# Expert numbers of a mixture-of-experts loop: packed words taken apart by shift and mask in place of two register loads per tile

**Profiler page.** How to read it: one execution, slowest core, us unless ns; L and a number is a source line. 1 busy time by engine, 2 the same in 40 slices (tenths; PEclk the granted TensorE clock), 3 DMA queues, 4 the chain that set the end, 5 groups by cost and what they waited for, 6 DMA issues and landing times. The chain is left out here.

```text
span 573.2 us, 12278 instructions
## 1 busy us (share of the span) xinstructions
PE 407.2 (71%) x3348; PEld 286.6 (50%) x3349; DVE 282.8 (49%) x818; ACT 213.6 (37%) x421; POOL 229.3 (40%) x281
## 2 busy tenths in 40 slices
PE   6776285776697795412877788887777777778880
PEld 2433254554364553312765666666666666566660
DVE  2688868888265888696222212232222222222220
ACT  1566455667656665550122212122211222222220
POOL 0454547564243443153243444444334433334331
PEclk9799659989796967555899989899999999999996
DMA  6788800112722116000022222212212222222211
GB/s 199 237 261 267 350 1 2 37 37 53 254 95 69 55 55 212 19 0 24 23 39 37 37 37 38 37 27 37 36 32 34 35 37 37 37 37 37 29 21 18
DMA packets 22584, 41.90 MB, mean 73 GB/s; under 512 B 3393, under 2 KB 17090, under 8 KB 21410
## 3 DMA queue, kind: packets, MB, share of 16 engines
q1 hardware_dynamic: 12770, 23.01, 12.1%
q0 software_dynamic: 7488, 10.23, 11.1%
q10 hardware_dynamic: 2304, 8.39, 4.6%
HBM read 29.95 MB, written 9.57 MB: 69 GB/s over the span
## 5 line engine op out<-in xcount | busy, mean ns | idle before, releaser
L640 PE MATMUL bank<-w_sb,x_sb 128*128 x312 | 120.0, 386 | 50.4 <-DVE x_sb L1289 22.5
L1296 DVE SCALAR_TENSOR_TENSOR x_sb<-bank,x_sb 128x512 f16<-128x512 f32 x78 | 54.0, 692 | 204.5 <-ACT x_sb L837 204.5
L837 ACT ACTIVATE x_sb<-bank 128x512 f16<-128x512 f32 x78 | 46.6, 597 | 241.2 <-PE bank L631 241.2
L629 PE MATMUL bank<-x_sb,w_sb 128*128 128x128 f16 x624 | 124.2, 223 | 0.4 <-issue 0.4
L631 PE MATMUL bank<-x_sb,w_sb 128*128 128x128 f16 x624 | 124.3, 223 | 0.0
L630 PE MATMUL bank<-x_sb,w_sb 128*128 128x128 f16 x624 | 124.0, 223 | 0.0
L945 POOL DMA_INDIRECT out<-x_sb,row_sb x39 | 62.1, 1592 | 126.2 <-DVE x_sb L1306 122.5
L641 PE MATMUL bank<-w_sb,x_sb 128*128 x312 | 85.9, 275 | 0.0
L629 PEld LDWEIGHTS bank<-x_sb,w_sb 128*128 x624 | 62.1, 100 | 38.1 <-issue 2.8
L630 PEld LDWEIGHTS bank<-x_sb,w_sb 128*128 x624 | 62.3, 100 | 3.6
L631 PEld LDWEIGHTS bank<-x_sb,w_sb 128*128 x624 | 62.2, 100 | 0.4
(11 more groups left out here) (168 smaller groups left out, 749.9 us busy)
## 6 DMA issues: line engine op xcount, KB each, us to landing
w_sb<-in_w ACTq DMA_DIRECT2D x16, 512.0 KB, 4.4
w_sb<-in_w SPq DMA_DIRECT2D x8, 1024.0 KB, 6.8
x_sb<-in_ctxT SPq DMA_DIRECT2D x16, 128.0 KB, 3.5
w_sb<-in_xq SPq DMA_DIRECT2D x4, 512.0 KB, 5.7
x_sb<-in_xr SPq DMA_DIRECT2D x1, 2048.0 KB, 8.0
w_sb<-w_sb SPq DMA_DIRECT2D x16, 128.0 KB, 2.4
out<-wkv_sb SPq DMA_DIRECT2D x16, 128.0 KB, 1.7
x_rows<-vgb_sb SPq DMA_DIRECT2D x16, 128.0 KB, 1.8
```

What stands on the lines that cost most here:

```text
L629: nc.tensor.matmul(dst, w_hi, g_hi, start=(c == 0), stop=False)
L640: nc.tensor.matmul(y_ps[par][:, :], h_hi, w[:, f * 2 * D:(f + 1) * 2 * D], start=(f == 0), stop=False)
L837: nc.scalar.activation(hT_sb[par][:, 0, half * 512:(half + 1) * 512], hT_ps[par][half][:, :], ACT.Relu).then_inc(hhi_done, 1)
L1296: nc.vector.scalar_tensor_tensor(hT_sb[par][:, 1, a:b], hT_ps[par][half][:, :], 0.0, hT_sb[par][:, 0, a:b], ALU.max, ALU.subtract).then_in ...
```

**Old kernel.**

| what | value |
|---|---|
| median of 3 runs | 574.58 us (572.96 to 574.9) |
| the profiled execution | 575.19 us, span 573.2 us |
| TensorE matmul busy | 407.2 us (71%) |
| VectorE / ScalarE / GpSimd busy | 282.8 / 213.6 / 229.3 us |
| mean granted TensorE clock | 0.878 of full speed |

**Computes.**

```python
gate_logits = jnp.einsum('bsd,ed->bse', x, gate_w)
top_v, top_i = jax.lax.top_k(gate_logits, TOP_K)          # TOP_K = 2
gates = jax.nn.softmax(top_v, axis=-1)
...
for e in range(NUM_EXPERTS):                              # 8
    h = jax.nn.relu(jnp.einsum('bsd,fd->bsf', x, w1[e]))  # D = 256, F = 1024
    y = jnp.einsum('bsf,df->bsd', h, w2[e])
    out = out + combine[..., e, None] * y
```

**Patch.** VectorE multiplies the expert numbers (0 to 7) of seven consecutive tiles by powers of eight and adds them up to one word; consecutive words share one tile, so that a word serves six steps with their look-ahead. TensorE loads the seven words into registers ahead of the loop, and each step shifts and masks the word. As the word is chosen when the program is built, TensorE's loop of 16 iterations becomes six loops of two or three iterations each, and the rest is unrolled. The other engines keep their loop.

```diff
+SPAN = 6
+WORDS = (ST + SPAN - 1) // SPAN
...
-        exp_f = carve(ST)
-        exp_i = carve(ST).bitcast(I32)
+        exp_f = carve(WORDS * SPAN + 1)
+        exp_part = picked[:, 0:WORDS, 0:SPAN + 1]
+        exp_word = gate_c[:, 0:WORDS]
+        exp_i = carve(WORDS).bitcast(I32)
...
-            def expert(j):
-
-                return pe.value_load(exp_i[0:1, col(j)], min_val=0, max_val=E - 1)
+            words = [pe.value_load(exp_i[0:1, w:w + 1], min_val=0, max_val=E ** (SPAN + 1) - 1) for w in range(WORDS)]
+
+            def expert(j, w):
+
+                return (words[w] >> ((j - w * SPAN) * 3)) & (E - 1)
...
-            def step4(j, par):
+            def step4(j, par, w):
 
                 if live(j + 2, ST):
                     rows_T(j + 2, par)
-                w2_of = pairs_of(E + expert(j))
+                w2_of = pairs_of(E + expert(j, w))
                 if live(j + 1, ST):
-                    w1_of = split(expert(j + 1))
+                    w1_of = split(expert(j + 1, w))
                     wait(pe, gT_done, j + 2)
...
-            pass4(pe, step4)
+
+            for w in range(WORDS):
+                first, end = w * SPAN, min((w + 1) * SPAN, ST)
+                if w == 0:
+                    step4(0, 0, 0)
+                    step4(1, 1, 0)
+                    first = 2
+                if end + 1 >= ST:
+                    for j in range(first, end):
+                        step4(j, j % 2, w)
+                else:
+                    with pe.Fori(first // 2, end // 2) as i:
+                        for u in range(2):
+                            step4(i * 2 + u, u, w)
...
-            chain(nc.vector.tensor_reduce(exp_f[:, :], exp_cmp[:, :, :], AX.X, ALU.add))
-            chain(ts(exp_f[:, :], exp_f[:, :], float(E - 1), None, ALU.min))
-            nc.vector.tensor_copy(exp_i[:, :], exp_f[:, :]).then_inc(exp_done, 1)
+            chain(nc.vector.memset(exp_f[:, ST:], 0.0))
+            chain(nc.vector.tensor_reduce(exp_f[:, 0:ST], exp_cmp[:, :, :], AX.X, ALU.add))
+            chain(ts(exp_f[:, 0:ST], exp_f[:, 0:ST], float(E - 1), None, ALU.min))
+
+            for i in range(SPAN + 1):
+                last = nc.vector.tensor_scalar(exp_part[:, :, i], exp_f[:, i:i + (WORDS - 1) * SPAN + 1:SPAN], float(E ** i), None, ALU.mult)
+            chain(last)
+            chain(nc.vector.tensor_reduce(exp_word[:, :], exp_part[:, :, :], AX.X, ALU.add))
+            nc.vector.tensor_copy(exp_i[:, :], exp_word[:, :]).then_inc(exp_done, 1)
```

More of the change, by code:

```diff
@@ L659, in _ @@
             rows_T(1, 1)
-            w1_of = split(expert(0))
+            w1_of = split(expert(0, 0))
             wait(pe, gT_done, 1)
@@ L1275, in _ @@
                                                  ALU.mult, ALU.mult))
-            chain(tt(exp_cmp[:, :, :], exp_f[:, :].unsqueeze(2).to_broadcast([P, ST, E]),
+            chain(tt(exp_cmp[:, :, :], exp_f[:, 0:ST].unsqueeze(2).to_broadcast([P, ST, E]),
                      const("iota_e").unsqueeze(1).to_broadcast([P, ST, E]), ALU.is_equal))
```

**Predicted.** The prediction took TensorE to set the expert loop's time, with a per-tile pause mostly from two register loads. It summed 574.6 - 35 (loop saving) + 1 (packing) = 540.6 us and predicted 540 us, range 527 to 562, chance 0.84 faster.

**Outcome.** Faster: a run takes 6.3% less time than it did.

The changed kernel takes 538.72 us (median of 4 runs, 535.79 to 539.43) against 574.74 us before (4 runs): a ratio of 0.9368, 95% interval 0.9334 to 0.9402, so 36.0 us less. The profiled execution has a span of 534.0 us.

What follows compares the result with a forecast made beforehand.

Steps and rivals of the forecast that it cites:

- The pause is mostly the two serial loads: Before the first second-layer matmul: TensorE's idle 50.4 us over 39 tiles, 1.29 us each, is mostly two serial expert-number loads.
- The matmuls follow one another without a pause except once per tile: In the expert loop: TensorE sets the time, pausing only before each tile's first second-layer matmul, 1.29 us each.
- The pause is a true wait for VectorE: Rival at the per-tile pause: TensorE really waits for VectorE, so time stays near 575 us; chance 0.06 within 0.3%.
- Seven loads ahead of the loop are mostly hidden behind the wait for the first gathered rows: Ahead of the loop: TensorE waits up to 5.1 us for gathered rows, which should hide most of the seven loads.
- VectorE's packing costs perhaps 1 us: Ahead of the loop: VectorE's nine small packing operations add perhaps 1 us.
- Shift, mask and addresses cost 0.4 us per tile, so 0.9 us are saved: In each tile: arithmetic for two experts remains, allowed 0.4 us, leaving a saving of 0.9 us x 39 = 35 us.
- The arithmetic might be redone at every matmul, or the short loops might stall on their code: Rival in TensorE's loop: either costs 0.4 us more than the loads per tile, ending about 590 us; chance 0.10 slower.
- GpSimd has room: In the expert loop: GpSimd, next in line, waits 3.3 us per tile, so a 0.9 us shorter tile doesn't make it limiting.

**Why the prediction was right.**

The main cause: two register loads per tile, and the four bounds checks that come with them, held TensorE for most of the 1.29 us per tile in which it stood still, and the change takes them out of the loop. In the trace before the change the 78 loads take 28 us of TensorE's instruction stream and their checks 22 us; the shifts and masks after it take 12 us. With the six new loops kept but the loads left in, the kernel took 579.8 us; with shift and mask in their place 538.7 us, 1.05 us per tile, some 3 us in all of it by a lower clock in the first of the two.

- *The pause is mostly the two serial loads.* The place and the sum were right, the reason was half the story. The prediction named no checks. With both loads kept and only the checks taken out the kernel fell from 574.6 to 558.0 us, 0.43 us per tile net of the masks put in; with one load, taking its two checks out gave 11.9 us, 0.31 us per tile. One load more lengthened the pause by 0.33 to 0.34 us, and going from two unchecked loads to one gave 558.0 - 547.0 = 11.0 us, 0.28 us per tile net of a shift. So two loads are some 0.6 to 0.7 us and four checks some 0.4 to 0.6 us; the trace before the change has 0.72 and 0.57 us from start to start. "Serial" held: neither loads nor checks hid one another.
- *The matmuls follow one another without a pause except once per tile.* So it looked in TensorE's busy time, and it was not the whole: taking the 1.29 us off the 7.40 us tile leaves 6.11 us, but with one register kept for all tiles a tile took 5.50 us. The sum did not need this step.
- *The pause is a true wait for VectorE* (the side on which nothing moves). It fell: the profile put 22.5 us of the pause down to a VectorE copy, but it shrank with each load or check taken out, while the semaphores waited for stayed the same, and with no load and no arithmetic it was gone and the kernel took 505.6 us. The copy that the profile names is not the one waited for: TensorE went on at 419.07 us in one tile, and the copy of that step began at 419.19 us.
- *Seven loads ahead of the loop are mostly hidden behind the wait for the first gathered rows.* They were, but not with much to spare: with their checks they filled TensorE's stream from 262.04 to 266.79 us, and the first transposes began at 266.80 us, right behind them; by the 1.84 us from the gather's end to its transposes, which three other gathers show, their rows were there at about 266.2 us (an estimate). The transposes of the second tile then waited for their own rows, until 268.18 us. From the last group of matmuls ahead of the loop (those that work out each slot's row, L605) to the first first-layer matmul it took 268.58 - 259.04 = 9.54 us, against 271.57 - 261.86 = 9.71 us before.
- *VectorE's packing costs perhaps 1 us.* It was less. The slots' rows were ready for the gather 264.19 - 261.86 = 2.33 us after those matmuls began before, and 261.76 - 259.04 = 2.72 us after the change, 0.4 us later. The second tile's transposes came 0.4 us later by it, but the load that used to follow them was gone, so that the first layer began no later.
- *Shift, mask and addresses cost 0.4 us per tile, so 0.9 us are saved.* Two tiles took 14.80 us before and 12.78 us after, 1.01 us per tile; the measured 36.0 us are 0.92 us per tile. The size was about right: 116 shifts and masks at 0.10 us are 0.3 us per tile. The arithmetic did not all stand in the old place: 8.7 us of issue remain ahead of the second layer and 13.9 us (2.8 us before) stand ahead of the first layer, where the number of the next tile is taken apart.
- *The arithmetic might be redone at every matmul, or the short loops might stall on their code* (the side on which it turns slower). The shift and mask are done once per step: the trace has three such instructions per tile of 64 matmuls. The six loops alone, with the loads left in, did cost: 5 us, 0.9% (interval 0.6 to 1.2%), of which 1.5 to 2 us go with a lower clock in that run. The sum put this at nothing, and a slightly larger gain in the loop and packing that cost nothing covered it; that the sum came within 2 us is in part luck.
- *GpSimd has room.* It had: its wait for results went from 3.3 to 2.3 us per tile.

A small part of the gain is the clock's. The mean granted clock in the loop was 0.98 of full speed from 320 to 480 us before (a few us in two tiles at 1.2 instead of 2.4 GHz; the tiles ahead of them had the same pauses as the rest of the loop) and 1.00 after, where the pauses are short. What made it fall was not tested. Before, the two stretches of four tiles that hold the drops took 30.40 and 30.29 us instead of 4 x 7.40 = 29.6 us, so 1.5 us at most of the 36 us are the clock's.

**What to carry to other kernels.**

When a matmul engine shows the same short pause with no real releaser at each step of a loop, list the instructions between the two matmuls, register loads and the range checks that come with them among them: here a load was worth about 0.3 us and the two checks of a load together as much, all in sequence. Loading packed values once ahead of the loop, or bounding the value by a mask in place of checks (one line, 16.6 us here), takes them off. What the matmuls' idle time shows is not all: with only 5.5 us of it left here ahead of the second layer, a tile still took 0.9 us longer than in a run with almost none of TensorE's register instructions in the loop. Compare when the same matmul starts in successive tiles.

**What the runs showed of the hardware.**

TensorE looks nearly full in the changed kernel and isn't. Busy times of the changed kernel from 320 to 480 us (us, PE, PEld, DVE, ACT, POOL, clock, DMA share, GB/s):

```profile
320.00:480.00 160.00, 151.93 (x1678) 111.07 (x1676) 51.94 (x99) 38.95 (x75) 74.61 (x100) 1.00 0.25 42
```

and of the kernel that used one expert's register for all tiles, without loads, shifts or masks and without the 40 address instructions per tile:

```profile
320.00:480.00 160.00, 160.00 (x1979) 129.87 (x1977) 61.32 (x117) 45.64 (x89) 84.38 (x113) 1.00 0.29 47
```

151.93 of 160 us are 95% busy, yet the other kernel gets 1979 matmuls into the same time where this one gets 1678, 18% more at the same granted clock. A matmul of 128 columns is listed with 0.22 us while the next one starts 0.06 us later, so small gaps vanish under the overlap. The Trainium skill, "Trainium Kernel Development and Optimization", section "Performance Expectations", says that matmul busy time is a bad metric for the distance to the roofline because matmuls are pipelined; these two rows agree. The starts of the weight loads tell where the changed kernel's tile is longer (medians of the loop's tiles, 0.93 us in all): 0.31 us between the transposes and the second layer, 0.36 us in the first of the eight blocks of two second-layer and six first-layer matmuls, where the next expert number is taken apart, 0.05 us in the next six blocks, and 0.21 us around the end of the loop's iteration.

So the address instructions hardly spread the matmuls of the later blocks, but they use up what could hide the rest. Before and after, some 40 of them per tile stand 0.124 us apart at the median, 4.96 us, in a tile whose matmuls alone need 5.50 us: about half a microsecond per tile is left for everything else in TensorE's stream. That is an estimate from these rows; no run took the address instructions out by themselves.

The pause also depends on how fast the matmuls ahead of it run. In the kernel before, a tile at the lower clock was followed by a shorter pause than the tile of the same kind at full clock (timeline of weight loads):

```profile
340.19 0.15 PEld L629 LDWEIGHTS bank<-x_sb,w_sb 128*128 x1 [0.28 <-issue]
...
343.45 0.27 PEld L470 LDWEIGHTS bank<-ident,x_sb 128*128 128x128 f16 x4
344.30 0.10 PEld L640 LDWEIGHTS bank<-w_sb,x_sb 128*128 128x128 f16 x1 [0.59 <-issue]
...
357.57 0.27 PEld L470 LDWEIGHTS bank<-ident,x_sb 128*128 128x128 f16 x4
359.29 0.10 PEld L640 LDWEIGHTS bank<-w_sb,x_sb 128*128 128x128 f16 x1 [1.46 <-issue]
```

The granted clock was 0.72 of full speed from 335 to 340 us and 1.00 from 350 to 357.5 us. In the first of these tiles TensorE's two register loads, which stand behind the transposes in the program, started at 342.53 and 343.29 us, ahead of the transposes at 343.45 us (L618, window 342 to 344.3 us):

```profile
L618 PEldq TENSOR_LOAD <-work x2: 307/308/310, 342.5 to 343.3; - x2
```

In the second they started at 357.57 and 358.31 us, no earlier than the transposes (357.57 us). So the register instructions run ahead of the matmuls when these are slow, and loads are then hidden behind the matmuls still queued: at 342.53 us 13 matmuls and the four transposes had yet to start. The Trainium skill, "Advanced Engine Details and Errata", section "Engine Queue Depths", gives TensorE a queue of 64 instructions, with the remark that tiling complicates it; no run here shows the number.
